# The second layer's MLP as jobs like the expert tiles

**Profile.** One profiled execution on the slowest core, in us unless ns is written; L12 is line 12 of the kernel. 1 busy time (PEld: TensorE's weight loads), 2 busy tenths in 40 slices (PEclk: granted clock), 3 DMA queues, 4 the chain that ended last, 5 costly groups with the idle time before them and its releaser, 6 DMA issues. The chain is left out here.

```text
span 874.6 us, 14593 instructions
## 1 busy us (share of the span) xinstructions
PE 773.6 (88%) x4413; PEld 650.0 (74%) x4413; DVE 628.9 (72%) x1888; ACT 529.3 (61%) x952; POOL 409.0 (47%) x639
## 2 busy tenths in 40 slices
PE   5979998998989999999999987949998879797986
PEld 4769987887878788788788876938786657576755
DVE  3788888888888879888788884228887664666442
ACT  1766765665666666656666654447776666666462
POOL 0035456656566556556556564400005655663630
PEclk9999999999999999999999998579999899998999
DMA  7634014314233233233242013375777655421220
GB/s 181 181 73 124 3 52 141 81 52 142 77 99 98 64 109 101 68 120 87 58 136 80 7 57 89 109 281 194 230 228 230 181 169 169 107 51 31 48 56 24
DMA packets 47430, 95.93 MB, mean 110 GB/s; under 512 B 13828, under 2 KB 29767, under 8 KB 42471
## 3 DMA queue, kind: packets, MB, share of 16 engines
q1 hardware_dynamic: 39511, 86.88, 33.3%
q0 software_dynamic: 7680, 8.43, 4.4%
q10 hardware_dynamic: 192, 0.06, 0.0%
HBM read 73.51 MB, written 46.52 MB: 137 GB/s over the span
## 5 line engine op out<-in xcount | busy, mean ns | idle before, releaser
L1060 POOL TENSOR_TENSOR prob<-expd,inv 128x464 f32<-128x464 f32 (+1 forms) x256 | 144.7, 584 | 172.5 <-DVE inv L853 161.7
L607 PEld LDWEIGHTS acc<-vals,probT 120*128 120x128 f32 x1024 | 134.1, 191 | 7.4 <-issue 0.9
L607 PE MATMUL acc<-vals,probT 120*128 120x128 f32 x1024 | 135.2, 275 | 0.7 <-issue 0.7
L775 ACT ACTIVATE vals<-val_ps 116x512 f32<-116x512 f32 x128 | 76.4, 597 | 83.1 <-PE val_ps L555 82.9
L562 PE MATMUL probT_ps<-ident,prob 128*120 128x128 f32 x512 | 80.0, 278 | 33.9 <-POOL prob L1060 33.3
L871 DVE TENSOR_TENSOR keys_lo<-key_ps,keys_hi 128x464 fp32r<-128x464 f32 x123 | 78.3, 636 | 40.8 <-ACT keys_hi L791 40.6
L797 ACT ACTIVATE expd<-shifted 128x480 f32<-128x480 f32 x128 | 77.0, 602 | 42.8 <-DVE shifted L863 42.8
L770 ACT ACTIVATE probT<-probT_ps 120x512 f32<-120x512 f32 x128 | 76.4, 597 | 34.0 <-PE probT_ps L562 33.2
L850 DVE TENSOR_REDUCE total<-expd 128x4 f32<-128x464 f32 (+1 forms) x256 | 89.9, 392 | 9.7 <-issue 5.2
L863 DVE TENSOR_TENSOR shifted<-score_ps,top 128x464 f32<-128x464 f32 (+1 forms) x256 | 92.5, 403 | 4.3
L859 DVE TENSOR_REDUCE top<-score_ps 128x4 f32<-128x464 f32 (+1 forms) x256 | 87.4, 383 | 10.6 <-PE score_ps L555 10.6
(11 more groups left out here) (334 smaller groups left out, 1775.1 us busy)
## 6 DMA issues: line engine op xcount, KB each, us to landing
w<-expert_rows SPq DMA_DIRECT2D x23, 1026.5 KB, 5.5
slot_outputs<-in_x SPq DMA_DIRECT2D x96, 211.0 KB
expert_rows<-expert_split SPq DMA_DIRECT2D x16, 512.0 KB, 3.6
xs<-slot_rows SPq DMA_DIRECT2D x23, 258.0 KB, 2.7
slot_outputs<-yo SPq DMA_DIRECT2D x23, 256.0 KB, 2.1
slot_rows<-in_x SPq DMA_DIRECT2D x15, 258.0 KB
vals<-vipa_scratch SPq DMA_DIRECT2D x128, 8.0 KB
expert_in<-in_w1T SPq DMA_DIRECT2D x8, 256.0 KB, 2.8
```

The source lines that it names most:

```text
L607: mm = nc.tensor.matmul(acc[:, b * DIM:(b + 1) * DIM], probT[:, h * TOK:(h + 1) * TOK], vals[s % 2][:, h * DIM:(h + 1) * DIM], start=(s == ...
L775: nc.scalar.activation(vals[u % 2][0:ORG, :], val_ps[0:ORG, :], ACT.Copy).then_inc(vals_ready, 1)
L1060: op = nc.gpsimd.tensor_tensor(out, part, bcast(inv[:, u % 2, seg, :], n), ALU.mult)
```

**Starting point.**

| | before |
|---|---|
| median of three runs | 880.59 us (879.29 to 882.83) |
| the profiled execution | 876.35 us, span 874.6 us |
| mean granted TensorE clock | 0.961 |
| TensorE matmul busy | 773.6 us, 88% of the span |
| VectorE busy | 628.9 us, 72% |
| ScalarE busy | 529.3 us, 61% |
| GpSimd busy | 409.0 us, 47% |

**Computes.**

```python
    def fake_quant_weight(w, bits=BITS):
        qmax = 2.0 ** (bits - 1) - 1
        scale = jnp.max(jnp.abs(w)) / qmax
        wq = jnp.clip(jnp.round(w / scale), -qmax - 1, qmax) * scale
        return w + jax.lax.stop_gradient(wq - w)
...
    h = qat_lora_linear(hidden_states, W_fc, b_fc, A_fc, B_fc)
    h = jax.nn.gelu(h, approximate=False)
    h = qat_lora_linear(h, W_proj, b_proj, A_proj, B_proj)
...
    x = x + jnp.tanh(g_ffn[1]) * _L1_ffn_ref(_layernorm(x, axis=-1), ...)
```

**Patch.** The MLP's two weight matrices are split in halves once (`work_hi`, `work_lo`), and an MLP job goes through the same code as a tile: input turned and split in `xT_hi`, `xT_lo`, three products up, gelu and split of the hidden chunk (ScalarE writes the high half for chunks 0 and 3, VectorE for 1 and 2, and VectorE the low half), three products down with the weights stationary, eviction to `yT` by ScalarE with the bias, four transposes back to `out_ps`, and VectorE's addition to x from there. The bias row and its two products go. Job counters are shared (`ORDER`). The last job's eviction and turn back stand behind the loop.

```diff
+    ORDER = {job: i for i, job in enumerate(job for job in JOBS if job)}
...
-        b_fc, b_row = sb("b_fc", [P, FCH]), sb("b_row", [1, GTOK])
-        b_hi, b_lo = sb("b_row_hi", [1, GTOK], F32R), sb("b_row_lo", [1, GTOK], F32R)
+        b_fc, b_out = sb("b_fc", [P, FCH]), sb("b_out", [P, 1])
+        work_hi, work_lo = (sb(n, [P, 2, FFN], F32R) for n in ("work_hi", "work_lo"))
...
+        def bias_in(kind, n, c):
+
+            return expert_bias(n, c) if kind == "tile" else b_fc[:, c:c + 1]
+
+        def weights(kind, n, first, c):
+
+            at = c * P
+            if kind == "tile":
+                return [w[n % BUFS][:, (0 if first else 2 * FFN) + half + at:(0 if first else 2 * FFN) + half + at + P] for half in (0, W_LO)]
+            return [t[:, 0 if first else 1, at:at + P] for t in (work_hi, work_lo)]
 
...
                 def up(s):
                     kind, n, c = PLAN.chunk(s)
                     ps, p = hid_ps[s % AHEAD][:, :], s // FCH
-                    if kind == "tile":
-                        if c == 0:
-                            pe.wait_ge(x_ready, n + 1)
+                    if kind is None:
+                        return
+                    if c == 0:
+                        pe.wait_ge(x_ready, PLAN.ORDER[kind, n] + 1)
+                        if kind == "tile":
                             pe.wait_ge(w_in[n % BUFS], 16 * (n // BUFS + 1))
-                        hi, lo = (w[n % BUFS][:, at + c * P:at + (c + 1) * P] for at in (0, W_LO))
-                        rhs = [t[p % 2][:, :] for t in (xT_hi, xT_lo)]
-                        nc.tensor.matmul(ps, hi, rhs[0], start=True, stop=False)
-                        nc.tensor.matmul(ps, lo, rhs[0], start=False, stop=False)
-                        nc.tensor.matmul(ps, hi, rhs[1], start=False, stop=True).then_inc(hid_mm, 1)
-                    if kind == "mlp":
-                        if c == 0:
+                        else:
                             pe.wait_ge(prepared, 1)
-                            pe.wait_ge(m_xT, n + 1)
-                        nc.tensor.matmul(ps, work[:, 0, c * P:(c + 1) * P], x2T[p % 2][:, :], start=True, stop=True).then_inc(up_mm, 1)
+                    hi, lo = weights(kind, n, True, c)
+                    rhs = [t[p % 2][:, :] for t in (xT_hi, xT_lo)]
+                    nc.tensor.matmul(ps, hi, rhs[0], start=True, stop=False)
+                    nc.tensor.matmul(ps, lo, rhs[0], start=False, stop=False)
+                    nc.tensor.matmul(ps, hi, rhs[1], start=False, stop=True).then_inc(hid_mm, 1)
 
                 def down(s):
                     kind, n, c = PLAN.chunk(s)
                     p, i = s // FCH, s % AHEAD
                     y = y_ps[p % 2]
-                    if c == 0 and kind:
-                        was, k = PLAN.earlier(p)
-                        if was == "tile":
-                            pe.wait_ge(y_out, k + 1)
-                        if was == "mlp":
-                            pe.wait_ge(x_done, k + 1)
-                    if kind == "tile":
-                        pe.wait_ge(low_ready, n * FCH + c + 1)
-                        hi, lo = (w[n % BUFS][:, 2 * FFN + at + c * DIM:2 * FFN + at + (c + 1) * DIM] for at in (0, W_LO))
-                        nc.tensor.matmul(y[:, :], hi, hid_hi[i][:, :], start=(c == 0), stop=False)
-                        nc.tensor.matmul(y[:, :], lo, hid_hi[i][:, :], start=False, stop=False)
-                        mm = nc.tensor.matmul(y[:, :], hi, hid_lo[i][:, :], start=False, stop=(c == FCH - 1))
-                        if c == FCH - 1:
-                            mm.then_inc(y_mm, 1)
-                    if kind == "mlp":
-                        if c == 0:
-                            nc.tensor.matmul(y[:, :], ones_r[0:1, :], b_hi[:, :], start=True, stop=False, skip_group_check=True)
-                            nc.tensor.matmul(y[:, :], ones_r[0:1, :], b_lo[:, :], start=False, stop=False, skip_group_check=True)
-                        pe.wait_ge(mlp_gelu, n * FCH + c + 1)
-                        for b in range(GB):
-                            mm = nc.tensor.matmul(y[:, b * DIM:(b + 1) * DIM], hid[i][:, b * TOK:(b + 1) * TOK],
-                                                  work[:, 1, c * DIM:(c + 1) * DIM], start=False, stop=(c == FCH - 1),
-                                                  skip_group_check=True)
-                        if c == FCH - 1:
-                            mm.then_inc(mlp_mm, 1)
+                    if kind is None:
+                        return
+                    if c == 0 and PLAN.earlier(p)[0]:
+                        pe.wait_ge(y_out, PLAN.ORDER[PLAN.earlier(p)] + 1)
+                    pe.wait_ge(low_ready, PLAN.ORDER[kind, n] * FCH + c + 1)
+                    hi, lo = weights(kind, n, False, c)
+                    nc.tensor.matmul(y[:, :], hi, hid_hi[i][:, :], start=(c == 0), stop=False)
+                    nc.tensor.matmul(y[:, :], lo, hid_hi[i][:, :], start=False, stop=False)
+                    mm = nc.tensor.matmul(y[:, :], hi, hid_lo[i][:, :], start=False, stop=(c == FCH - 1))
+                    if c == FCH - 1:
+                        mm.then_inc(y_mm, 1)
 
...
-                def back(j):
+                def back(kind, n):
+                    j = PLAN.ORDER[kind, n]
                     pe.wait_ge(y_out, j + 1)
-                    out_free("tile", j)
+                    out_free(kind, n)
...
                 def gelu(s):
                     kind, n, c = PLAN.chunk(s)
                     i = s % AHEAD
-                    if kind == "tile":
-                        act.wait_ge(hid_mm, n * FCH + c + 1)
-                        op = nc.scalar.activation(hid[i][:, :], hid_ps[i][:, :], ACT.Gelu, bias=expert_bias(n, c))
-                        if not high_from_dve(c):
-                            op = nc.scalar.activation(hid_hi[i][:, :], hid_ps[i][:, :], ACT.Gelu, bias=expert_bias(n, c))
-                        op.then_inc(gelu_ready, 1)
-                    if kind == "mlp":
+                    if kind is None:
+                        return
+                    act.wait_ge(hid_mm, PLAN.ORDER[kind, n] * FCH + c + 1)
+                    op = nc.scalar.activation(hid[i][:, :], hid_ps[i][:, :], ACT.Gelu, bias=bias_in(kind, n, c))
+                    if not high_from_dve(c):
+                        op = nc.scalar.activation(hid_hi[i][:, :], hid_ps[i][:, :], ACT.Gelu, bias=bias_in(kind, n, c))
+                    op.then_inc(gelu_ready, 1)
+
+                def turned(kind, n, p):
+                    if kind == "attention":
+                        act.wait_ge(consts2_ok, 1)
                         act.wait_ge(prepared, 1)
-                        act.wait_ge(up_mm, n * FCH + c + 1)
-                        nc.scalar.activation(hid[i][:, :], hid_ps[i][:, :], ACT.Gelu, bias=b_fc[:, c:c + 1]).then_inc(mlp_gelu, 1)
-
-                def turned(kind, n, p):
-                    if kind == "tile":
-                        act.wait_ge(x_turn, n + 1)
-                        nc.scalar.activation(xT_hi[p % 2][:, :], turn_ps[:, :], ACT.Copy).then_inc(x_hi, 1)
-                    elif kind == "mlp":
-                        act.wait_ge(m_turn, n + 1)
-                        nc.scalar.activation(x2T[p % 2][:, :], turn_ps[:, :], ACT.Copy).then_inc(m_xT, 1)
-                    else:
-                        act.wait_ge(consts2_ok, 1)
                         act.wait_ge(a_turn, n + 1)
                         nc.scalar.activation(q1[:, :], turn_ps[:, :], ACT.Identity, bias=one[:, 0:1]).then_inc(a_xT, 1)
-
-                def result(j):
+                    else:
+                        act.wait_ge(x_turn, PLAN.ORDER[kind, n] + 1)
+                        nc.scalar.activation(xT_hi[p % 2][:, :], turn_ps[:, :], ACT.Copy).then_inc(x_hi, 1)
+
+                def result(kind, n):
+                    j = PLAN.ORDER[kind, n]
                     act.wait_ge(y_mm, j + 1)
-                    nc.scalar.activation(yT[j % 2][:, :], y_ps[PLAN.AT["tile", j] % 2][:, :], ACT.Identity,
-                                         bias=expert_bias(j, FCH)).then_inc(y_out, 1)
+                    nc.scalar.activation(yT[j % 2][:, :], y_ps[PLAN.AT[kind, n] % 2][:, :], ACT.Identity,
+                                         bias=expert_bias(n, FCH) if kind == "tile" else b_out[:, 0:1]).then_inc(y_out, 1)
 
...
                 def split(s):
                     kind, n, c = PLAN.chunk(s)
                     i = s % AHEAD
-                    if kind == "tile":
-                        dve.wait_ge(gelu_ready, n * FCH + c + 1)
-                        if high_from_dve(c):
-                            own(nc.vector.tensor_copy(hid_hi[i][:, :], hid[i][:, :]))
-                        nc.vector.tensor_tensor(hid_lo[i][:, :], hid[i][:, :], hid_hi[i][:, :], ALU.subtract).then_inc(low_ready, 1)
-
-                def turned(n, p):
-                    dve.wait_ge(x_hi, n + 1)
```

(79 more changed lines are left out.)

**After the run.** New time over old: 1.0129, so slower.

| | before | after |
|---|---|---|
| median | 881.12 us (879.29 to 882.83, 4 runs) | 893.78 us (891.41 to 894.15, 4 runs) |
| ratio | | 1.0129, 95% interval 1.0103 to 1.0154 |
| the profiled execution | 876.35 us, span 874.6 us | 894.15 us, span 892.4 us |
| mean granted TensorE clock | 0.961 | 0.949 |
| TensorE / VectorE / ScalarE busy | 773.6 / 628.9 / 529.3 us | 765.2 / 660.3 / 543.5 us |

What follows compares the result with a forecast made beforehand. TensorE was taken to bound the stretch at the kernel's end with the second layer's MLP jobs. 880.6 us plus 17 us of TensorE work and 2 us in the last job gave about 899 us, 890 to 908 eight times in ten.

Steps and rivals of the forecast that it cites:

- the main term: Second layer's eight MLP jobs: TensorE gets 2.9 us more per job, 23 us in all, 17 us on the chain.
- The time of one single-pass product: MLP products on TensorE: 0.43 us each, so three take 1.29 us against 0.86 or 0.89 us per float32 chunk.
- three quarters: MLP jobs at the kernel's end: about 41.6 of 56 us of TensorE's work sits on the chain of waits.
- More operations on VectorE and ScalarE: Per MLP job: six more on VectorE, three on ScalarE; part shows as waits, similar amount returns through TensorE starved less.
- The eviction, the turn back and the turned input's low half in the last job: Last MLP job: 0.68, 0.44 and an estimated 0.7 us, covered by nothing, end it about 2 us later.
- The split of the weights: In the tile stage, long before the weights' use: should cost nothing.
- The rival: New TensorE work fills idle time before attention steps, clock stays up, shorter accumulator wait wins: about 875 us; faster by over 0.5%: 3%.

Runs made afterwards that it cites:

- e1T: Not a run: a buffer in the profile rows, read with values by TensorE's attention product into out_ps.

**Why the prediction was right on the time and wrong on the cause.**

The prediction was 899 us, in a range of 890 to 908 us; 893.78 us was measured. The direction and the time came out, but by luck: the main term stood on a misread number and had the wrong sign, and the work that really cost the time was priced at nothing. The main cause of the loss is that each of the MLP's 32 hidden chunks must now be split in halves: with the split left out of the changed kernel it took 879.5 us, 0.9981 of the kernel before (0.9957 to 1.0004), against 1.0129 with it; and with the split alone added to the kernel before it took 903.4 us, 1.0250.

- **The time of one single-pass product: the step that failed.** The prediction took 0.43 us, so three products (1.29 us) looked longer than one float32 matmul (0.86 us), and TensorE was to get 2.9 us more per job, 23 us in all, 17 us on the path. But that 0.43 us was read in stretches where the granted clock was 0.50 to 0.54, and the 0.86 us at full clock. At full clock a pass takes 0.23 us, so three take 0.70 us. With all at full clock a job loses 4 x (1.75 - 1.40) us in its products and 0.66 us in the two bias products (forecast as 0.86 us), and gains 0.44 us for the turn back: 1.6 us less per job, 13 us less in all, where 23 us more were forecast. With the hidden split left out, at nearly the clock of the kernel before, TensorE was busy 761.1 us, 12.5 us less than before; in the changed kernel, at a lower clock, 8.4 us less. With three quarters of 13 us taken off in place of the 17 us added, the prediction's sum would have given some 873 us. With one of three products left out on each side, 15 us less for TensorE, the kernel still took 891.8 us, a ratio of 1.0114 whose interval overlaps the changed kernel's.

- **More operations on VectorE and ScalarE, "part of that to show as waits", offset by TensorE being starved less: wrong.** The counts were nearly right (seven more of VectorE per job, not six; three of ScalarE), but given no price, and the offset did not come. This was the loss. VectorE's part of the split (32 subtractions of 0.69 us and 16 copies of 0.43 us, 29 us by their records, which overlap; 25.7 us of busy time) alone, put back with no product waiting for it, made the kernel without the split go from a ratio of 0.9981 to 1.0096, about 10 us. ScalarE's part alone, 16 second gelus, made it 1.0031 (1.0002 to 1.0059), about 4 us. Together 14 us; the whole split takes 13 us, from 0.9981 to 1.0129. That sum leaves no share for TensorE's own wait for the low half, but the wait was not run alone, the intervals leave room for a few us either way, and the traces show some of it. TensorE's waits with the split left out (total us, times, longest us):

```profile
PE turn_ps L1429 <- DVE xn L1670: 26.0, 11, 4.1
PE y_ps L1462 <- DVE hid_lo L1600: 2.0, 1, 2.0
```

  and in the changed kernel:

```profile
PE turn_ps L1429 <- DVE xn L1666: 28.6, 11, 4.9
PE y_ps L1459 <- DVE hid_lo L1596: 6.4, 4, 2.1
```

  The first of each pair is the wait for the normalised rows of the attention or the MLP, the second that for a low half: 2.6 and 4.4 us more with the split.

- **The mechanism behind it.** Each engine does its work in program order, and the same VectorE and ScalarE carry the second attention's chain of the next groups between the MLP's chunks. In the changed kernel's timeline of VectorE, at the last group (start, length, idle time before in brackets):

```profile
868.34 0.42 DVE L1595 CAST hid_hi<-hid 128x512 fp32r<-128x512 f32 x1
868.79 0.69 DVE L1596 TENSOR_TENSOR hid_lo<-hid,hid_hi 128x512 fp32r<-128x512 f32 x1
869.40 0.42 DVE L1595 CAST hid_hi<-hid 128x512 fp32r<-128x512 f32 x1
869.85 0.69 DVE L1596 TENSOR_TENSOR hid_lo<-hid,hid_hi 128x512 fp32r<-128x512 f32 x1
870.46 0.17 DVE L1718 RECIPROCAL inv<-total 128x4 f32<-128x4 f32 x1
871.01 0.69 DVE L1596 TENSOR_TENSOR hid_lo<-hid,hid_hi 128x512 fp32r<-128x512 f32 x1 [0.38 <-ACT hid_hi L1537]
871.62 1.12 DVE L1694 SCALAR_TENSOR_TENSOR x_sb<-out_ps,inv,x_sb 128x128 f32<-128x128 f32 x4
```

  and of its TensorE:

```profile
869.44 1.05 PE L1522 MATMUL out_ps<-values,e1T 120*128 120x128 f32 x8
```

  The attention's product is done at 870.49 us, 869.44 plus 1.05. VectorE first waits for ScalarE's second gelu, subtracts, and only then adds the result at 871.62 us. Before, the same step came right behind the product, which ends at 854.83 us:

```profile
853.77 1.06 PE L1524 MATMUL out_ps<-values,e1T 120*128 120x128 f32 x8
...
854.94 1.13 DVE L1694 SCALAR_TENSOR_TENSOR x_sb<-out_ps,inv,x_sb 128x128 f32<-128x128 f32 x4 [4.86 <-PE out_ps L1524]
```

  1.0 us is lost in this one step; from the last group's second addition to this step it went from 14.7 us (840.22 to 854.94) to 20.1 us (851.48 to 871.62). TensorE's next turns wait for such steps, as its waits above show. Its granted clock over the end fell too, from 0.94 to 0.90, and that takes back part of what the shorter products gave: the same 4301 matmul instructions kept it busy for 761.1 us with the split left out (mean clock 0.959), 766.8 us with ScalarE's part alone (0.953), 765.5 us with VectorE's part alone (0.954) and 765.2 us in the changed kernel (0.949). So 4 to 6 us of TensorE's time goes with the lower clock in each kernel with a part of the split. No run separates how much of the loss is this and how much the waits; the clock doesn't rank these kernels, whose losses are 4, 10 and 13 us.

- **The eviction, the turn back and the turned input's low half in the last job, "about 2 us": right way, about half the size.** The stretch from the last group's attention result to the last addition went from 16.3 to 17.4 us, 1.1 us. Without eviction and turn back of all eight outputs the kernel took 895.7 us, 1.0155 (1.0110 to 1.0200), no less than with them.

- **The split of the weights, which "should cost nothing": no cost could be told.** From the eleventh tile's output to the fourteenth's, where the weights are split, the traces took 30.8 us before and 33.2 us after; but the kernel before with the hidden split alone, which prepares its weights as before, took 32.2 us there too, and the changed kernel without the hidden split 32.0 us.

- **The rival, TensorE's new work filling idle time, the clock staying up and the kernel at 875 us.** It didn't come: TensorE's work shrank, and the mean granted clock fell from 0.961 to 0.949.

**What to carry to other kernels.**

Read every duration of a TensorE instruction together with the granted clock of its own window, and compare two forms only at the same clock: here rows at half clock turned a gain of some 13 us of TensorE's time into a forecast cost of 23 us. When an engine's work is replaced by cheaper work that needs helpers on other engines, price the helpers first, and ask what stands behind them in their program order: 26 us more of VectorE's busy time, with no product waiting for it, cost 10 us through the attention steps queued behind it. A forecast that meets the time can still be wrong in its cause, and the sign of the change in a busy time, here TensorE's, can show that at once.

**What the runs showed of the hardware.**

A float32 matmul of 512 columns took 0.86 us at full clock, 3.7 times the 0.23 us of a single-pass product, and two levels of the granted clock, 1.0 and 0.5, gave that product 0.23 and 0.43 us. The Trainium skill, TensorE: Matmul & The Clock Gate, "Wait — 56ns, not 53.3ns?", gives 426.7 ns cold and 215.7 ns warm from start to start for 512 columns; the cold figure agrees, and the warm one lies 6% under the 0.23 us of these traces. Taking 15 us of products away from TensorE lowered its busy time by 2.6 us only, with the mean granted clock at 0.932 for 0.949: less work at a lower clock filled nearly the same time. Each return of ScalarE from the exponential to gelu, and each way there, took a table load of 1.28 us: 16 of them in the last 200 us, in every trace of this case.
